# One pool of eight PSUM banks, and the low part of a three-pass product waited for inside it

### Which function is being tuned?

```python
def layer(x, adj):                          # x: 16, 512, 256
    h = layernorm(x)
    q, k, v = heads(h @ Wq), heads(h @ Wk), heads(h @ Wv)
    sim = where(adj[:, None], einsum('bhid,bhjd->bhij', q, k) * 64 ** -0.5, -float_max)
    x = x + merge(einsum('bhij,bhjd->bhid', softmax(sim), v)) @ Wo + bo
    y = layernorm(x)
    normed = layernorm(y) * ln_g + ln_b
    tok = normed @ attn_w.T + attn_b + y    # expert e takes batches e and e + 8
    z = gelu(tok @ fc1_w[e].T + fc1_b[e]) @ fc2_w[e].T + fc2_b[e]
    return x + gelu(z @ next_w.T + next_b)
```

### Which lines change?

The eight banks form one pool. A table, `BANK_ORDER`, gives the bank of each product in the order in which TensorE takes them, and each waits until the last product in its bank has been read. Each three-pass product makes the passes that need no low part of the activations first, and waits for that low part inside the product. The first product of all, for q and k, is laid out anew in the same sense. Token rows are laid on partitions in another way: partition p holds rows 4p to 4p+3 instead of p, p+128, p+256, p+384, in the loads of x and of the adjacency and in the store; the mask is written with its columns in the matching order. All engines' lists are reordered, and the warming matmuls go from 19 ahead of the list and 5 early in it to 15 and 2.

```diff
-WARM_UP = 19
+WARM_UP = 15
+BANK_ORDER = [
+    0, 1, 2, 3, 4, 5, 6, 7, 0, 1, 3, 2, 5, 6, 7, 0, 4, 5, 3, 2, 6, 7, 1, 3, 4, 0, 2, 6, 1, 3,
...
 PE_ORDER = [
-    ('xT', 0, 0), ('warm', 0, 0), ('warm', 0, 0), ('warm', 0, 0), ('xT', 0, 1), ('warm', 0, 0),
-    ('warm', 0, 0), ('qk', 0, 0), ('qk', 0, 2), ('scores', 0, 0), ('qk', 0, 3), ('scores', 0, 1),
-    ('v', 0, 0), ('scores', 0, 2), ('turn', 0, 0), ('turn', 0, 1), ('xT', 1, 0), ('scores', 0, 3),
...
+    ('xT', 0, 0), ('warm', 0, 0), ('xT', 0, 1), ('warm', 0, 0), ('qk', 0, 0), ('v', 0, 0),
+    ('scores', 0, 0), ('scores', 0, 1), ('qk', 0, 2), ('qk', 0, 3), ('xT', 1, 0), ('scores', 0, 2),
...
-        score_ps = [bank(f"score_ps{i}") for i in range(2)]
-        pT_ps = [bank(f"pT_ps{i}") for i in range(2)]
-        o_ps = bank("o_ps")
-        work_ps = [bank(f"work_ps{i}") for i in range(WORK_BANKS)]
-
-        fc2_ps = [score_ps, pT_ps]
+        banks = [bank(f"bank{i}") for i in range(BANKS)]
...
         def bank_free(kind, b, j):
-            before = WORK.index((kind, b, j)) - WORK_BANKS
-            return (bank_read(*WORK[before]),) if before >= 0 else ()
+            before = taken_before[kind, b, j]
+            return (bank_read(*before),) if before else ()
...
-            x_d = x.rearrange("b (t p) d -> b p t d", p=P)
-            adj_d = adj.rearrange("b (t p) k -> b p t k", p=P)
-            out_d = out.rearrange("b (t p) d -> b p t d", p=P)
+            x_d = x.rearrange("b (p t) d -> b p t d", t=QT)
+            adj_d = adj.rearrange("b (p t) k -> b p t k", t=QT)
+            out_d = out.rearrange("b (p t) d -> b p t d", t=QT)
...
-            def split_product(ps, lhs, rhs, blocks):
-                passes = [(a, b, c) for c in range(blocks) for a, b in ((0, 0), (0, 1), (1, 0))]
+            def split_product(ps, lhs, rhs, blocks, low, low_done):
+                first = [(a, b, c) for c in range(blocks) for a, b in ((0, 0), (1 - low[0], 1 - low[1]))]
+                passes = first + [(*low, c) for c in range(blocks)]
                 for i, (a, b, c) in enumerate(passes):
+                    if i == len(first):
+                        pe.wait_ge(*low_done)
                     last = mm(ps, lhs[a](c), rhs[b](c), start=(i == 0), stop=(i == len(passes) - 1))
...
             def first_qk_products():
                 ps = [take_bank("qk", 0, j) for j in range(2)]
-                pe.wait_ge(wqkv_lo_done, 1)
...
+                pe.wait_ge(wqkv_hi_done, 1)
                 for u in range(2):
+                    pe.wait_ge(xT_hi_done, at(2, 0, u))
+                    passes(u, (1, 0), wqkv_hi, xT_hi, opens=True)
+                    if u == 0:
+                        pe.wait_ge(wqkv_lo_done, 1)
+                    passes(u, (1, 0), wqkv_lo, xT_hi)
                     pe.wait_ge(xT_lo_done, at(2, 0, u))
                     for j in (1, 0):
+                        last = passes(u, (j,), wqkv_hi, xT_lo, closes=True)
...
             def scores(b, m):
                 if t == 0:
-                    pe.wait_ge(q_lo_done, at(PAIRS, b, pair))
-                    pe.wait_ge(k_lo_done, at(PAIRS, b, pair))
-                if g >= 1:
-                    pe.wait_ge(masked_done, 2 * g)
+                    pe.wait_ge(k_hi_done, at(PAIRS, b, pair))
+                    pe.wait_ge(q_hi_done, at(PAIRS, b, pair))
+                ps = [take_bank("scores", b, 2 * m + r) for r in range(2)]
...
                 for i, (q, k) in enumerate(((q_hi, k_hi), (q_hi, k_lo), (q_lo, k_hi))):
+                    if t == 0 and i > 0:
+                        pe.wait_ge(k_lo_done if i == 1 else q_lo_done, at(PAIRS, b, pair))
...
             def values(b, h):
+                split = TILES * b + 2 * QT * (h // 2 + 1) - 1 + h % 2
+                pe.wait_ge(pT_hi_done, split)
+                ps = take_bank("values", b, h)
                 for c in range(QT):
-                    mm(o_ps[:], v_cat[:, c, h, :], pT_hi[:, head % 2, c, :], start=(c == 0), stop=False)
-                    last = mm(o_ps[:], v_cat[:, c, h, :], pT_lo[:, head % 2, c, :], start=False, stop=(c == QT - 1))
+                    mm(ps[:], v_cat[:, c, h, :], pT_hi[:, head % 2, c, :], start=(c == 0), stop=False)
+                pe.wait_ge(pT_lo_done, split)
+                for c in range(QT):
+                    last = mm(ps[:], v_cat[:, c, h, :], pT_lo[:, head % 2, c, :], start=False, stop=(c == QT - 1))
...
             def fc2_products(b, j, c_out):
-                pe.wait_ge(h_lo_done, at(HC, b, j))
-                for i, (w, h) in enumerate(((fc2_hi, h_hi), (fc2_hi, h_lo), (fc2_lo, h_hi))):
+                pe.wait_ge(h_hi_done, at(HC, b, j))
+                for i, (w, h) in enumerate(((fc2_hi, h_hi), (fc2_lo, h_hi), (fc2_hi, h_lo))):
+                    if i == 2:
+                        pe.wait_ge(h_lo_done, at(HC, b, j))
...
                 for t in range(QT):
-                    G.tensor_scalar(mask[:, b, t, :], adj_u8[:, b, t, :], -1.0, -MASKED, ALU.add,
+                    G.tensor_scalar(mask[:, b, t, :].rearrange("p (s k) -> p s k", s=QT),
+                                    adj_u8[:, b, t, :].rearrange("p (k s) -> p s k", s=QT), -1.0, -MASKED, ALU.add,
                                     ALU.mult).then_inc(mask_done, 1)
```

More of the change, by code:

```diff
@@ new lines @@
+BANK_ORDER = [
[5 rows of a table added]
+]
+PE_ORDER = [
+    ('xT', 0, 0), ('warm', 0, 0), ('xT', 0, 1), ('warm', 0, 0), ('qk', 0, 0), ('v', 0, 0),
+    ('scores', 0, 0), ('scores', 0, 1), ('qk', 0, 2), ('qk', 0, 3), ('xT', 1, 0), ('scores', 0, 2),
+    ('scores', 0, 3), ('turn', 0, 0), ('v', 0, 1), ('xT', 1, 1), ('turn', 0, 1), ('turn', 0, 2),
+    ('qk', 1, 0), ('scores', 0, 4), ('scores', 0, 5), ('turn', 0, 3), ('turn', 0, 4), ('qk', 1, 1),
+    ('scores', 0, 6), ('turn', 0, 5), ('turn', 0, 6), ('qk', 1, 2), ('scores', 0, 7), ('turn', 0, 7),
+    ('turn', 0, 8), ('values', 0, 0), ('values', 0, 1), ('turn', 0, 9), ('turn', 0, 10), ('turn', 0, 11),
+    ('turn', 0, 12), ('turn', 0, 13), ('scores', 1, 0), ('turn', 0, 14), ('qk', 1, 3), ('scores', 1, 1),
+    ('scores', 1, 2), ('scores', 1, 3), ('turn', 0, 15), ('values', 0, 2), ('values', 0, 3), ('turn', 1, 0),
+    ('turn', 1, 1), ('scores', 1, 4), ('scores', 1, 5), ('turn', 1, 2), ('turn', 1, 3), ('shift', 0, 0),
+    ('wo', 0, 0), ('turn', 1, 4), ('wo', 0, 1), ('v', 1, 0), ('turn', 1, 5), ('v', 1, 1),
+    ('turn', 1, 6), ('scores', 1, 6), ('scores', 1, 7), ('turn', 1, 7), ('values', 1, 0), ('nT', 0, 0),
+    ('nT', 0, 1), ('values', 1, 1), ('attn', 0, 0), ('attn', 0, 1), ('yT', 0, 0), ('yT', 0, 1),
+    ('turn', 1, 8), ('turn', 1, 9), ('turn', 1, 10), ('turn', 1, 11), ('turn', 1, 12), ('turn', 1, 13),
[11 rows of a table added]
+    ('fc2b', 1, 6), ('fc2b', 1, 7), ('next', 1, 0), ('next', 1, 1), ('next', 1, 2), ('next', 1, 3),
+    ('nextb', 1, 0), ('nextb', 1, 1), ('nextb', 1, 2), ('nextb', 1, 3),
@@ L65 @@
 ]
 ACT_ORDER = [
[L67 to L88, removed]
+    ('wqkv', 0, 0), ('x', 0, 0), ('x', 0, 1), ('wqkv', 0, 1), ('wqkv', 0, 2), ('k', 0, 0),
@@ new lines @@
+    ('q', 0, 0), ('v', 0, 0), ('exp', 0, 0), ('exp', 0, 1), ('wsq', 0, 0), ('k', 0, 1),
+    ('x', 1, 0), ('exp', 0, 2), ('exp', 0, 3), ('split', 0, 0), ('exp', 0, 4), ('q', 0, 1),
+    ('x', 1, 1), ('exp', 0, 5), ('split', 0, 1), ('v', 0, 1), ('split', 0, 2), ('exp', 0, 6),
+    ('exp', 0, 7), ('q', 1, 0), ('split', 0, 3), ('exp', 0, 8), ('wsq', 0, 2), ('split', 0, 4),
+    ('exp', 0, 9), ('split', 0, 5), ('exp', 0, 10), ('split', 0, 6), ('exp', 0, 11), ('k', 1, 0),
+    ('wattn', 0, 0), ('q', 1, 1), ('exp', 0, 12), ('split', 0, 7), ('exp', 0, 13), ('split', 0, 8),
@@ new lines @@
+    ('exp', 0, 14), ('second', 0, 0), ('second', 0, 1), ('split', 0, 9), ('bnext', 0, 0), ('split', 0, 10),
+    ('o', 0, 0), ('split', 0, 11), ('exp', 0, 15), ('split', 0, 12), ('split', 0, 13), ('split', 0, 14),
+    ('exp', 1, 0), ('exp', 1, 1), ('k', 1, 1), ('exp', 1, 2), ('split', 0, 15), ('exp', 1, 3),
+    ('exp', 1, 4), ('second', 0, 2), ('exp', 1, 5), ('second', 0, 3), ('split', 1, 0), ('split', 1, 1),
+    ('exp', 1, 6), ('o', 0, 1), ('split', 1, 2), ('split', 1, 3), ('exp', 1, 7), ('split', 1, 4),
@@ new lines @@
+    ('exp', 1, 8), ('v', 1, 0), ('split', 1, 5), ('v', 1, 1), ('exp', 1, 9), ('split', 1, 6),
+    ('split', 1, 7), ('exp', 1, 10), ('n', 0, 0), ('second', 1, 0), ('n', 0, 1), ('exp', 1, 11),
+    ('second', 1, 1), ('exp', 1, 12), ('exp', 1, 13), ('exp', 1, 14), ('yT', 0, 0), ('yT', 0, 1),
+    ('a', 0, 0), ('split', 1, 8), ('a', 0, 1), ('exp', 1, 15), ('split', 1, 9), ('split', 1, 10),
+    ('split', 1, 11), ('split', 1, 12), ('split', 1, 13), ('split', 1, 14), ('o', 1, 0), ('split', 1, 15),
+    ('hidden', 0, 0), ('hidden', 0, 1), ('second', 1, 2), ('hidden', 0, 2), ('second', 1, 3), ('o', 1, 1),
@@ L89 @@
+    ('hidden', 0, 3), ('hidden', 0, 4), ('hidden', 0, 5), ('hidden', 0, 6), ('hidden', 0, 7), ('n', 1, 0),
+    ('yT', 1, 0), ('n', 1, 1), ('yT', 1, 1), ('a', 1, 0), ('a', 1, 1), ('y2', 0, 0),
```

(130 more changed lines are left out.)

52 lines of the change are left out of this document (18 added, 34 removed), and 38 rows, old and new, of tables (BANK_ORDER, DVE_ORDER, PE_ORDER).

### Where does the old version spend its time?

The page is one execution under the profiler, slowest core; times in us unless marked ns, Lnnn a source line. Parts: engine busy times, 40 slices in busy tenths (PEclk is TensorE's granted clock), DMA queues, the critical chain, the costliest instruction groups (busy, mean ns, idle before and its releaser), DMA issues.

```text
span 148.3 us, 2444 instructions; the slowest of 8 cores (147.4 to 148.3 us)
## 1 busy us (share of the span) xinstructions
PE 141.2 (95%) x796; PEld 110.5 (74%) x796; DVE 106.4 (72%) x272; ACT 95.2 (64%) x190; POOL 66.1 (45%) x85
## 2 busy tenths in 40 slices
PE   6999989899999999997999999999999999999991
PEld 2368567568767667895788888898888888888891
DVE  0777989999989988999999737838867281305163
ACT  3063769997799788627697997571654594247151
POOL 3308059484996995528035999993500000000000
PEclk9999999999999999999999999999999999999998
DMA  4799380000000007300000000000000000101104
GB/s 139 170 267 288 56 256 0 0 0 2 0 7 0 0 2 174 109 4 0 0 0 0 4 0 0 0 2 2 4 0 0 0 0 4 35 0 35 35 11 166
DMA packets 6510, 6.58 MB, mean 44 GB/s; under 512 B 481, under 2 KB 6242, under 8 KB 6498
## 3 DMA queue, kind: packets, MB, share of 16 engines
q1 hardware_dynamic: 6498, 6.43, 15.4%
HBM read 5.38 MB, written 1.05 MB: 43 GB/s over the span
## 4 chain that ended last, share of the span: by engine, by line
PE 71%; DVE 12%; DMA 6%; issue 5%; ACT 3%; SPq 2%; DVEq 0%
PE work_ps L422 26%; PE pT_ps L598 7%; PE score_ps L598 7%; PE pT_ps L542 7%; DMA x_rows<-in_x 6%; PE o_ps L556 6%; PE score_ps L531 6%; PE o_ps L557 5%; PE work_ps L615 3%; PE work_ps L439 2%; DVE probs L905 2%; DVE stats L823 2%; PE work_ps L618 1%; ACT pT_hi L651 1%; DVE qk L813 1%
## 5 line engine op out<-in xcount | busy, mean ns | idle before, releaser
L1045 POOL TENSOR_SCALAR probs<-probs,inv_total 128x512 f32<-128x512 f32 x32 | 22.2, 705 | 19.1 <-DVE inv_total L913 19.1
L695 ACT ACTIVATE probs<-probs,shift 128x512 f32<-128x512 f32 x32 | 23.0, 720 | 1.8 <-DVE shift L905 1.7
L813 DVE TENSOR_TENSOR pT_lo<-pT_ps,pT_hi 128x512 fp32r<-128x512 f32 x32 | 21.1, 681 | 4.1 <-ACT pT_hi L651 3.9
L813 DVE TENSOR_TENSOR wqkv_split<-hid,qk 128x512 fp32r<-128x512 f32 x16 | 12.7, 800 | 13.1 <-ACT qk L651 13.0
L905 DVE CUSTOM_DVE_ANT_0 probs<-score_ps,mask 128x512 f32<-128x512 f32 x32 | 21.1, 681 | 1.4 <-POOL mask L1038 0.7
L651 ACT ACTIVATE pT_hi<-pT_ps 128x512 fp32r<-128x512 f32 x32 | 18.4, 594 | 5.7 <-PE pT_ps L542 5.6
L542 PEld LDWEIGHTS pT_ps<-ident,probs 128*128 128x128 f32 x128 | 14.1, 140 | 6.2 <-issue 3.8
L542 PE MATMUL pT_ps<-ident,probs 128*128 128x128 f32 x128 | 18.2, 278 | 0.5 <-DVE pT_lo L813 0.3
L531 PE MATMUL score_ps<-qk 64*128 64x512 f32 x96 | 15.4, 425 | 1.4 <-DVE shift L905 1.1
L766 ACT ACTIVATE hid<-work_ps,cols 128x512 f32<-128x512 f32 x16 | 11.0, 685 | 5.4 <-PE work_ps L422 5.0
L1013 POOL TENSOR_TENSOR rstd<-var_eps,minus_half 128x2 f32<-128x2 f32 x12 | 8.9, 756 | 12.2 <-DVE var_eps L833 8.0
(11 more groups left out here) (111 smaller groups left out, 327.5 us busy)
## 6 DMA issues: line engine op xcount, KB each, us to landing
w_raw<-in_w_fc SPq DMA_DIRECT2D x2, 1024.0 KB, 6.4
x_rows<-in_x SPq DMA_DIRECT2D x4, 256.0 KB, 5.5
w_raw<-in_w_qkv SPq DMA_DIRECT2D x3, 256.0 KB, 7.0
hid<-in_w_sq SPq DMA_DIRECT2D x1, 768.0 KB, 7.1
adj_words<-in_adj SPq DMA_DIRECT2D x2, 256.0 KB, 6.7
out<-mask SPq DMA_DIRECT2D x4, 128.0 KB, 1.8
out<-n_rows SPq DMA_DIRECT2D x4, 128.0 KB, 1.9
bo_rows<-in_b_o SPq DMA_DIRECT2D x1, 128.0 KB, 7.0
```

The source lines that it names most:

```text
L695: A(probs[:, i, :], probs[:, i, :], ACT.Exp, bias=shift[:, i:i + 1], scale=-1.0, accum_out=total[:, i:i + 1]).then_inc(exp_done, 1)
L813: V.tensor_tensor(dst, src, f32(hi), ALU.subtract).then_inc(done, 1)
L1045: G.tensor_scalar(probs[:, i, :], probs[:, i, :], inv_total[:, i:i + 1], 1.0, ALU.mult, ALU.mult).then_inc(probs_done["pool"], 1)
```

### How long did it take before?

| what | before |
|---|---|
| time, median of 3 runs | 150.07 us |
| the profiled execution's own time | 150.06 us |
| its span on the slowest core | 148.3 us (the cores: 147.4 to 148.3) |
| TensorE matmuls busy | 141.2 us, 95% of the span, 796 instructions |
| VectorE busy | 106.4 us, 72% |
| ScalarE busy | 95.2 us, 64% |
| GpSimd busy | 66.1 us, 45% |
| DMA packets | 6510, 6.58 MB |
| TensorE, 10 to 20 us | 9.75 us busy |
| TensorE, 80 to 140 us | 60.0 us of 60 busy |

### What was predicted before the run?

TensorE was taken to bound the kernel; 150.07 us less 1.0 us at the start and 0.8 us in the middle gave 148.3 us, with 146.5 to 150.4 us expected to hold it 8 times in 10.

### What happened to the run time?

Run time went down by 3.4%.

| | before | after |
|---|---|---|
| executions compared | 149.77 to 150.28 us (4) | 144.46 and 145.27 us (2) |
| ratio | 1 | 0.9657, 95% interval 0.9603 to 0.9711 |
| span of core 0 | 147.8 us | 142.5 us |
| TensorE's first product starts (core 0) | 10.12 us | 8.77 us |
| TensorE's last matmul ends (core 0) | 144.78 us | 138.66 us |

In two of the four executions after, the profiled one among them, some cores ran at a clock of 0.83 and the time was 160 us; these two times are left out, and the lines here come from cores at or near the full clock (0.994 or more), core 0 after against core 0 before.

What follows compares the result with a forecast made beforehand.

Steps and rivals of the forecast that it cites:

- What bounds the kernel: Whole kernel: TensorE bounds it, never idle from 80 us on, 57.4 us busy of 60 between 20 and 80 us.
- The start: Before the first product: beginning with the high parts saves 0.6 to 1.0 us; 1.0 us taken for the whole start.
- The longer pieces of the loads: Loads of x and adjacency, four neighbouring rows to a partition: may advance the start by a few tenths more.
- The middle: From 20 to 80 us: TensorE stands idle 2.6 us, of which 0.8 us was taken as gain.
- the pool of banks: Scores, 20 to 80 us: eight banks let the next pair be written meanwhile, against about 1.1 us idle before scores.
- VectorE, 3.1 us from full: From 20 to 80 us: VectorE, nearly full, can give back only part of the idle time.
- That the tail stays: End of the kernel: stays as it was, with no gain or loss counted.
- That waits inside a product cost nothing by themselves: TensorE's products: waiting for the low part inside a product adds no time by itself.
- The way to a slower kernel: Mask from stride-four bytes and worse VectorE order double 2.6 us idle, start gains nothing: about 152 us; slower 0.14.
- Its other half: VectorE's work in a worse fitting order, which with the slow mask would give about 152 us.

### Why was the prediction wrong?

**The main cause of the outcome** is a reordering of all engines' work in which TensorE takes up products before their low parts are ready and takes banks well before the old split would have released them. From 20 to 80 us it then never stops, and its scores stand together in 9 runs instead of 16. It needs three parts at once, as taking one away shows. Spans are medians over the cores with a granted clock of 0.994 or more; first to last product is the range over such cores of one execution.

| kernel | of the time before | span | first to last product |
|---|---|---|---|
| before | 1 | 147.9 us | 134.6 to 134.9 us |
| changed | 0.9657 | 142.5 us | 129.7 to 130.5 us |
| changed, old layout of rows | 0.9608 | 142.4 us | 129.7 to 130.6 us |
| changed, low parts waited for ahead of each product | 1.0003 | 149.15 us | 135.5 to 136.2 us |
| changed, lists and warming matmuls of before, with a table of banks made for them | 0.9938 | 147.4 us | 134.5 to 135.2 us |
| the same, banks split as before | 0.9941 | 147.7 us | 134.6 to 135.1 us |
| changed, one of the eight banks unused | 0.995 (one execution) | 147.4 us | 134.4 to 134.9 us |

So with the old lists the waits inside, with the order of passes and the layout that go with them, bring 0.6% at most (0.2 us by the spans), and the pool adds 0.3 us or nothing; the new lists without the waits inside gain nothing. The other 2.8% is the lists', and only with the rest of the change. That the pool is needed rests on the loss with seven banks and on this: the new lists with the banks split as before cannot run, so their share without any pool stays open.

**What bounds the kernel** was said rightly: TensorE. It had no gap from 80 us to its last matmul, before or after, and what was won ahead reached the end, 6.1 us on core 0, but for 0.8 us at the tail.

**The start** was forecast at 1.0 us, as the first product would begin with the high parts. It was 1.35 us on core 0 (10.12 to 8.77 us). With the low parts waited for ahead it began at 9.66 us, so 0.9 us of it is the wait inside; the rest is the new order, which turns x earlier. The longer pieces of the loads, for which a few tenths were allowed, gave no difference in time: with the old layout put back the kernel had 0.9608 (0.9453 to 0.9764).

**The middle is the step that failed.** It was put at 0.8 us: TensorE's idle time from 20 to 80 us, 2.6 us, was taken as all that could be won, the pool of banks as what wins it, and VectorE, 3.1 us from full, as the reason why only part comes back. It measured 4.76 us between first and last product. Three things were wrong in it.

First, the parts that carry it had no term. The waits inside a product were priced at the start only, and the new order of the lists only as a way to lose. With the low parts waited for ahead, first to last product took 135.5 us on most cores, against 129.9 us on core 0 of the changed kernel and 134.65 us before. The part that had the term, the pool, took nearly all waits of the scores for their banks away on the old lists (0.17 us left of 1.1), and yet first to last product stayed at 134.5 us, as TensorE then waited for GpSimd's division and for v.

Second, the busy share hid time that could be won. The profile's idle time between first and last product fell by 2.5 us, from 2.65 to 0.15 us; the other half of the gain was counted as busy before. By an estimate from the starts of matmuls, a run of scores costs 0.33 to 0.37 us beside its matmuls' steady spacing, whether one product stands in it or two, and there are 9 runs in place of 16: about 2.5 us. No run tested this alone. The counts point the same way: from 20 to 80 us core 0 ran 373 matmuls before and 401 after (20 of the 28 more are short ones of 128x128), while the busy time rose only from 57.6 to 60.0 us.

Third, VectorE's nearly full windows were taken as a limit well below their own 3.1 us. VectorE took 1.9 us more work into the 60 us (56.9 to 58.8) and 1.0 us more into the 20 us ahead of them (13.7 to 14.7), and its last masking began at 74.4 in place of 79.6 us. Its idle time ahead of the masking fell from 1.4 to 0.2 us. That both engines had been waiting in part for each other is argued from these rows, not tested.

**That the tail stays** was wrong by 0.8 us, in the other direction: from the last matmul to the end it takes 3.8 us on core 0 in place of 3.0, as the last four results are added and stored together. It is the lists: with the lists of before the new layout has 3.0 us too. With the new lists and the old layout it took 3.4 us (138.67 to 142.1 us, another core and execution), so the store's layout may add a part there; that was not taken apart.

**That waits inside a product cost nothing by themselves** held where it can be read. The 192 matmuls of fc1 and fc2 took 44.7 us before, from start to start, and 44.8 us with waits inside every product; their low parts were ready in time. The Trainium skill says in "TensorE: Matmul & The Clock Gate", section "Step-by-step: what each phase is for", that TensorE takes up the next instruction before the last has drained. The trace agrees: six matmuls of fc2 with two waits among them start 0.23 us apart, though the profile gives each one 0.39 us.

```profile
133.95 1.40 PE bank L644 x6
```

**The way to a slower kernel**, a mask made slowly because it reads bytes with a stride of four, did not come about: 617 ns for 128x512 in both layouts. Its other half, an order that fits badly, did not come about either, but what a misfit can cost was seen elsewhere: one table of banks for the old lists made the kernel 2.2% slower than before, by waits of 1.0 and 2.2 us for two banks.

### What carries over to other kernels?

Where two engines both show a few per cent of idle time in the same stretch and wait for each other, that idle time need not bound either engine's gain: count the instructions in the window as well as the busy share, and look at the starts of short steps, alone and in a row. Buffers that come free earlier, or waits that are put off to the pass that needs them, are worth only what the order of work makes of them; price the order with them, and test each part by taking it out of the whole as well as by putting it into the old kernel. A shared pool needs a table made from the times at which each buffer is really read, since two badly placed takes cost more here (2.8%) than the whole pool brought to the old order.
